# Second stage tile by tile, near columns in PSUM, and one block for all three stages of a deformable convolution

**Trace summary.** One profiled execution on the slowest core, in us unless ns is written; L12 is line 12 of the kernel. 1 busy time (PEld: TensorE's weight loads), 2 busy tenths in 40 slices (PEclk: granted clock), 3 DMA queues, 4 the chain that ended last, 5 costly groups with the idle time before them and its releaser, 6 DMA issues.

```text
span 3430.3 us, 53262 instructions
## 1 busy us (share of the span) xinstructions
PE 3101.4 (90%) x15660; PEld 2498.8 (73%) x15660; DVE 2844.4 (83%) x5155; ACT 2369.5 (69%) x4490; POOL 2395.6 (70%) x1701
## 2 busy tenths in 40 slices
PE   6996777775899999999999999999999999999999
PEld 6995444342688778777777787777778788787789
DVE  6545777784888989898888889888889898988987
ACT  4563222222878888787878878788788888887886
POOL 0002656662888888888888888888888888888884
PEclk9997888887899999999999999999999999999999
DMA  9996787785999999999999999999999999999995
GB/s 305 326 342 224 281 295 269 252 282 202 357 347 357 354 351 340 348 340 350 345 339 359 329 358 353 342 357 332 346 343 361 346 355 357 342 363 328 363 361 210
DMA packets 454308, 1124.38 MB, mean 328 GB/s; under 512 B 42797, under 2 KB 199981, under 8 KB 454113
## 3 DMA queue, kind: packets, MB, share of 16 engines
q0 software_dynamic: 244672, 891.09, 70.5%
q1 hardware_dynamic: 121376, 143.90, 12.3%
q10 hardware_dynamic: 88192, 88.61, 7.6%
HBM read 986.42 MB, written 137.04 MB: 328 GB/s over the span
## 4 chain that ended last, share of the span: by engine, by line
DVE 28%; DMA 17%; issue 15%; PE 5%; ACT 4%; POOL 3%; DVEq 0%; POOLq 0%; ACTq 0%
DMA gather<-table,plan_in 17%; DVE gather L977 13%; DVE val L984 8%; PE psum_acc L1049 5%; DVE val_lo L991 4%; POOL gather L918 3%; ACT gather L931 2%; DVE z_sb L998 2%; DVE stage L1008 1%; ACT val L938 1%; ACT val_hi L944 1%; PE psum_val L1036 1%; DVEq L975 0%; ACT z_sb L953 0%; POOLq L915 0%
## 5 line engine op out<-in xcount | busy, mean ns | idle before, releaser
L918 POOL DMA_INDIRECT gather<-table,plan_in x1521 | 2076.5, 1365 | 508.0 <-issue 385.2
L977 DVE SCALAR_TENSOR_TENSOR gather<-gather,plan_in 128x512 f32<-128x512 f32 x1521 | 1133.8, 745 | 295.4 <-ACT gather L931 291.4
L931 ACT ACTIVATE gather<-gather,plan_in 128x512 f32<-128x512 f32 x1521 | 1091.7, 718 | 376.9 <-DMA gather<-table,plan_in 360.9
L1049 PE MATMUL psum_acc<-val_hi,w_hi 128*128 128x512 f32 (+2 forms) x3096 | 1239.4, 400 | 21.4 <-ACT z_sb L953 20.9
L1049 PE MATMUL psum_acc<-val_hi,w_lo 128*128 128x512 f32 (+2 forms) x3096 | 1201.6, 388 | 0.0
L1049 PE MATMUL psum_acc<-val_lo,w_hi 128*128 128x512 f32 (+2 forms) x3096 | 1200.7, 388 | 0.0
L938 ACT ACTIVATE val<-gather,plan_in 128x256 f32<-128x256 f32 x1521 | 757.9, 498 | 112.6 <-DVE gather L977 111.6
L984 DVE SCALAR_TENSOR_TENSOR val<-gather,plan_in,val 128x256 f32<-128x256 f32 x1521 | 726.3, 478 | 0.0
L1049 PEld LDWEIGHTS psum_acc<-val_hi,w_hi 128*128 128x128 f32 x3096 | 585.1, 189 | 149.7 <-ACT z_sb L953 46.8
L1049 PEld LDWEIGHTS psum_acc<-val_hi,w_lo 128*128 128x128 f32 x3096 | 583.9, 189 | 119.3
L1049 PEld LDWEIGHTS psum_acc<-val_lo,w_hi 128*128 128x128 f32 x3096 | 585.6, 189 | 102.5
(11 more groups left out here) (74 smaller groups left out, 1883.8 us busy)
## 6 DMA issues: line engine op xcount, KB each, us to landing
stage<-x SPq DMA_DIRECT2D x68, 512.0 KB, 6.9
out<-stage SPq DMA_DIRECT2D x136, 256.0 KB, 5.0
area_a<-x SPq DMA_DIRECT2D x68, 384.0 KB, 6.5
gather<-table,plan_in POOLq DMA_INDIRECT x1521, 6.4
table<-y_stage ACTq DMA_DIRECT2D x26, 896.0 KB, 6.8
table<-area_a ACTq DMA_DIRECT2D x26, 896.0 KB, 6.1
table<-y_stage ACTq DMA_DIRECT2D x26, 768.0 KB, 6.2
table<-area_a ACTq DMA_DIRECT2D x26, 768.0 KB, 13.2
```

The costliest lines, as they stand in the source:

```text
L918: nc.gpsimd.indirect_dma_start(gather2[:, slot(r, i), :], None, table2, bass.IndirectOffsetOnAxis(ap=row.bitcast(u32), axis=0))\
L931: nc.scalar.activation(near, near, ACT.Identity, scale=weight(r, i, 0)).then_inc(near_scaled, 1)
L977: nc.vector.scalar_tensor_tensor(out=near, in0=gather2[:, slot(r, i), 2 * C_MID:4 * C_MID], scalar=weight(r, i, 1), in1=near, op0=ALU.mult ...
L1049: last = nc.tensor.matmul(psum_acc[:, oc, 0:n], a[:, w, oc * P:(oc + 1) * P], b[:, r % VALS, kt, 0:n], start=(w == 0 and a is w2_hi and b ...
```

**Old kernel.**

| what | value |
|---|---|
| time, median of 3 runs (lowest to highest) | 3430.75 us (3412.89 to 3433.0) |
| the profiled execution: its time, its span | 3432.14 us, 3430.3 us |
| PE busy, share of the span | 3101.4 us, 90% |
| DVE busy | 2844.4 us, 83% |
| ACT busy | 2369.5 us, 69% |
| POOL busy | 2395.6 us, 70% |
| DMA | 1124.38 MB, 328 GB/s over the span |
| chain that ended last | DVE 28%, DMA 17%, issue 15%, PE 5%, ACT 4%, POOL 3% |

**Task.**

```python
def _dcnv2(x, w_off, b_off, w, b, k, pad):
    P = k * k
    om = lax.conv_general_dilated(x, w_off, (1, 1), [(pad, pad), (pad, pad)]) + b_off[None, :, None, None]
    oy, ox = (om[:, :P], om[:, P:2 * P])
    mask = jax.nn.sigmoid(om[:, 2 * P:])
    sy = oy + base_y[None]   # base_y, base_x: the pixel plus the tap's shift
    sx = ox + base_x[None]
    val = _bilinear(x, sy, sx) * mask[:, None]
    return jnp.einsum('ncphw,ocp->nohw', val, w.reshape(w.shape[0], C, P)) + b[None, :, None, None]

h = _bn_lrelu(_dcnv2(x, w_off1, b_off1, w1, b1, 1, 0), g1, bb1, m1, v1)
h = _bn_lrelu(_dcnv2(h, w_off2, b_off2, w2, b2, 3, 1), g2, bb2, m2, v2)
return x + h
```

**Change tried.** The three stages become functions whose parts run one after the other in a single block, on a shared area of SBUF and of PSUM. In the second stage, ScalarE scales the two near columns of a tile (512 values) into PSUM, and VectorE adds the far columns (512 values) to them, then the upper and the lower line (256 each), and applies the leaky ReLU, in an order that goes tile by tile; h has two buffers instead of one. TensorE convolves a band in three parts, spread over tiles. The plan of a chunk is split between VectorE (`place`, `modulate`) and ScalarE (`hats`), and the pixel grid with the tap shifts comes from memory. The first eight gathers of the second and of the third stage may start before the table they read is all written (they are given its first rows alone). The samples of the third stage's first two taps are computed while the second stage drains. In the third stage the near columns go to two buffers in PSUM, `psum_val` has one buffer instead of two, `val_hi` and `val_lo` two instead of three, and TensorE multiplies a tap one tap after it transposed it, not two.

```diff
-        val_hi = sb("val_hi", [P, VALS, KT2, BLOCK_PX], f32r)
-        val_lo = sb("val_lo", [P, VALS, KT2, BLOCK_PX], f32r)
+        val_hi = sb("val_hi", [P, 2, KT2, BLOCK_PX], f32r)
+        val_lo = sb("val_lo", [P, 2, KT2, BLOCK_PX], f32r)
...
+        B_SIZE = SLOTS * 4 * C_MID + Q_SIZE
+        C_SIZE = 4265
+        Y_SIZE = CHUNK * C_MID
+        G_SIZE = 2 * (CHUNK + 1) * 2 * TAPS
+        AT_Y = B_SIZE
+        AT_A = AT_Y + Y_SIZE
+        AT_C = AT_A + A_SIZE
+        AT_G = AT_C + C_SIZE
+        arena = sb("arena", [P, AT_G + G_SIZE])
...
+        y_stage = h_other = arena[:, AT_Y:AT_Y + Y_SIZE].rearrange("p (t c) -> p t c", t=CHUNK)
...
+        psum_acc = psum_t[:, 0:4 * 512].rearrange("p (k n) -> p k n", k=KT1)
+        psum_val = psum_t[:, 4 * 512:6 * 512].rearrange("p (k n) -> p k n", k=KT2)
+        psum_near = psum_t[:, 6 * 512:8 * 512].rearrange("p (v n) -> p v n", v=NEARS)
+
+        bias_psum = psum_t[:, 7 * 512:7 * 512 + C_MID]
...
+        def load_plan(sp, s):
+            n, t = SUPER_TILES[s], FIRST_TILE[s]
+            sp.dma_start(plan_in[:, s % 2, 0:n, :], plan2[:, t + 1:t + 1 + n, :]).then_inc(plan_loaded[s % 2], 16)
...
+                act.wait_ge(w1_scaled, 1)
+                nc.scalar.activation(bias_psum, bias1, ACT.Copy).then_inc(bias_ready, 1)
...
+            def near_bank(t):
+                at = 512 * (5 + t % 2)
+                return psum_t[:, at:at + 2 * C_MID]
...
+                    if t == 0:
+
+                        pool.wait_ge(w2_split, SLABS)
+                        pool.wait_ge(chain1, PLAN_STEPS_1)
+                        for half in range(2):
+                            pool.wait_ge(table1_written[half], (FIRST_CHUNKS + 1) * 32)
+                    if t == SLOTS:
+
+                        pool.wait_ge(chain1, 2 * PLAN_STEPS_1)
+                        for half in range(2):
+                            pool.wait_ge(table1_written[half], (CHUNKS + 1) * 32)
                     if t >= SLOTS:
-                        pool.wait_ge(sampled, t + 1 - SLOTS)
+                        pool.wait_ge(sampled1, t + 1 - SLOTS)
...
+                pe.wait_ge(const_ready, 1)
+                for t in range(TILES + DRAIN):
+                    if t < TILES:
+                        transpose_h(t)
+                    if t == last_tile(BAND_COUNT - 1) + PLACED:
+                        begin_transpose()
+                    for nth in range(3):
+                        if t - 3 - nth in BAND_AT:
+                            convolve(BAND_AT[t - 3 - nth], nth)
+                    if t - PLACED in BAND_AT:
+                        turn(BAND_AT[t - PLACED])
+
+                pe.wait_ge(chain2, (CHUNKS - 1) * (CHAIN + 1) + 1)
+                pe.wait_ge(gate_ready, CHUNKS)
...
+            def on_scalar(act, begin_unit, begin_upper):
+                def near(t):
+                    act.wait_ge(gathered[t % SLOTS], (t // SLOTS + 1) * 16)
+                    if t >= 2:
+                        act.wait_ge(lines_ready, t - 1)
+                    nc.scalar.activation(near_bank(t), gather1[:, t % SLOTS, 0:2 * C_MID], ACT.Identity,
+                                         scale=weights1[:, 0, t:t + 1]).then_inc(near_scaled, 1)
...
+                def hats(c):
+
+                    n = plan_tiles(c)
+                    act.wait_ge(chain2, c * (CHAIN + 1) + 5)
+                    if c:
+                        act.wait_ge(plan_written, c * 16)
+                    nc.scalar.activation(wide(hat_near, n), wide(spot, n), ACT.Abs).then_inc(hat_half, 1)
+                    nc.scalar.activation(wide(hat_far, n), wide(spot, n), ACT.Abs,
+                                         bias=minus_one[:, 0:1]).then_inc(hat_half, 1)
+                    for v, hat in enumerate((hat_near, hat_far)):
+                        act.wait_ge(hat_half, 2 * c + v + 1)
+                        nc.scalar.activation(planned(c, n, v), axis(hat, n, 1), ACT.Relu,
+                                             scale=-1.0, bias=plus_one[:, 0:1])
+                        last = nc.scalar.activation(axis(hat, n, 0), axis(hat, n, 0), ACT.Relu,
+                                                    scale=-1.0, bias=plus_one[:, 0:1])
+                    last.then_inc(hat_ready, 1)
...
+                    if 0 <= t - TILES - 1 < BEGUN:
+
+                        if t == TILES + 1:
+                            act.wait_ge(lines_ready, TILES)
+                            act.wait_ge(upper_added, TILES)
+                        begin_unit(t - TILES - 1)
+                begin_upper()
+                modulation(CHUNKS - 1)
+                hats(CHUNKS - 1)
...
+                def add_far(t):
+                    dve.wait_ge(near_scaled, t + 1)
+                    nc.vector.scalar_tensor_tensor(
+                        out=gather1[:, t % SLOTS, 0:2 * C_MID], in0=gather1[:, t % SLOTS, 2 * C_MID:4 * C_MID],
+                        scalar=weights1[:, 1, t:t + 1], in1=near_bank(t), op0=ALU.mult, op1=ALU.add)\
+                        .then_inc(lines_ready, 1)
...
+                    dve.wait_ge(lines_ready, t + 1)
+                    nc.vector.scalar_tensor_tensor(
+                        out=h_buf(c)[:, j, :], in0=gather1[:, t % SLOTS, 0:C_MID],
+                        scalar=weights1[:, 2, t:t + 1], in1=bias_psum, op0=ALU.mult, op1=ALU.add)\
+                        .then_inc(upper_added, 1)
...
+                def add_lower(t):
+                    dve.wait_ge(upper_added, t + 1)
+                    v = h_buf(t // CHUNK)[:, t % CHUNK, :]
+                    nc.vector.scalar_tensor_tensor(
+                        out=v, in0=gather1[:, t % SLOTS, C_MID:2 * C_MID],
+                        scalar=weights1[:, 3, t:t + 1], in1=v, op0=ALU.mult, op1=ALU.add)\
+                        .then_inc(sampled1, 1)
+
+                def activate(t):
+                    c, j = divmod(t, CHUNK)
+                    dve.wait_ge(sampled1, t + 1)
+                    v = h_buf(c)[:, j, :]
+                    nc.vector.scalar_tensor_tensor(out=v, in0=v, scalar=SLOPE, in1=v,
+                                                   op0=ALU.mult, op1=ALU.max).then_inc(h_ready, 1)
...
+                def place(c):
+
+                    n, at = plan_tiles(c), c * (CHAIN + 1)
+                    s, k = wide(spot, n), wide(corner, n)
+                    dve.wait_ge(gate_ready, c + 1)
+                    dve.wait_ge(grid_loaded[c % 2], (c // 2 + 1) * 16)
                     if c:
+                        dve.wait_ge(hat_ready, c)
                         dve.wait_ge(plan_written, c * 16)
-                    dve.wait_ge(turned, min((c + 1) * len(BANDS), CHUNKS * len(BANDS) + 1))
-                    steps = [0]
-
-                    def link_in_chunk(ins):
-                        steps[0] += 1
-                        ins.then_inc(chain, 1)
-                        dve.wait_ge(chain, c * PLAN_STEPS_2 + steps[0])
-
-                    sample_plan(dve, link_in_chunk, gate_ready, om_ready, tiles, TAPS, off_bank(c)[:, 0:tiles, 0:N_OFF],
-                                c * CHUNK, lambda q: plan_sb[:, 0:tiles, q * TAPS:(q + 1) * TAPS],
-                                plan_sb[:, 0:tiles, 4 * TAPS:PLAN].bitcast(u32), c + 1, base=0)
-                    assert steps[0] == PLAN_STEPS_2, steps
-
-                for c in range(CHUNKS):
-                    for b in range(len(BLOCKS)):
-                        sample_h(c, b)
-                        if b == 2 and c:
-                            plan_chunk(c - 1, CHUNK)
-                plan_chunk(CHUNKS - 1, CHUNK)
-                plan_chunk(CHUNKS, 1)
-
-
-        early.close()
-        psum_acc = ctx.enter_context(nc.psum_tensor("psum_acc", [P, KT1, BLOCK_PX], f32))
-        psum_val = ctx.enter_context(nc.psum_tensor("psum_val", [P, 2, KT2, BLOCK_PX], f32))
-        gather2 = sb("gather2", [P, GATHERS, 4 * C_MID])
-        val = sb("val", [P, VALS, GROUP_TILES, C_MID])
-        plan_in = sb("plan_in", [P, 2, GROUP_TILES, PLAN])
-        stage = sb("stage", [P, 2, KT1, BLOCK_PX])
-        z_sb = sb("z_sb", [P, KT1, BLOCK_PX])
-
-        with ExitStack() as phase:
-            def sem(name):
-                return phase.enter_context(nc.semaphore(name))
-
-            plan_loaded = [sem(f"plan_loaded_{b}") for b in range(2)]
+                    link(nc.vector.tensor_tensor(s, offs[:, 0:n, 0:2 * TAPS], grid_sb[:, c % 2, 0:n, :], ALU.add), at + 1)
+                    link(nc.vector.tensor_scalar(k, s, 0.0, float(HEIGHT - 1), ALU.max, ALU.min), at + 2)
+                    link(nc.vector.tensor_scalar(k, k, -0.5, ROUND, ALU.add, ALU.add), at + 3)
+                    link(nc.vector.tensor_scalar(k, k, ROUND, None, ALU.subtract), at + 4)
+                    link(nc.vector.tensor_tensor(s, s, k, ALU.subtract), at + 5)
+                    link(nc.vector.scalar_tensor_tensor(out=axis(corner, n, 0), in0=axis(corner, n, 0),
```

(173 more changed lines are left out.)

564 lines of the change are left out of this document (268 added, 296 removed).

**Outcome.** The edit saved 6.7% of the run time.

The changed kernel takes 3198.48 us (median of 8 runs, 3193.16 to 3208.07) against 3430.8 us before (8 runs): a ratio of 0.9329, 95% interval 0.9305 to 0.9353. It is 232 us faster, which is more than the range allowed. Every ratio in this text is to the kernel before, run beside the kernel in question.

What follows compares the result with a forecast made beforehand. The prediction saw no full engine in the second stage, only waiting, and the third paced by DMA beside TensorE. Savings of 85 + 30 + 5 + 10 = 130 us gave 3300 us, range 3225 to 3375 us.

Steps and rivals of the forecast that it cites:

- four terms: Whole kernel: 85 us from the second stage, 30 and 5 us at the two borders, 10 us from the third stage.
- The pace of the second stage: Second stage: less waiting brings a tile from 2.96 to 2.45 us, so 169 tiles save about 85 us.
- three limits: Second stage: VectorE (1.95 us and some plan), TensorE and DMA all lie near 2.2 us a tile after the change.
- The 5 us for early gathers: First border, into the second stage: gathers that start early should save 5 us.
- The third stage: Third stage: paced by DMA (0.94 busy, 348 GB/s) beside TensorE, gathers keep their bytes; 10 us saved over 387 taps.
- The thinner pipeline: Third stage: it costs some slack, counted within the 10 us saved there.
- a loss of 0.4 us a tap: Third stage, one psum_val buffer and one tap of distance: 387 taps would cost 155 us, 3455 us; slower given chance 0.07.
- The drain: Border from second to third stage: samples and gathers of the first two taps hidden there save about 30 of 64 us.

**Why the prediction was wrong: the right direction, two terms too small.**

The forecast was 3300 us, in a range from 3225 to 3375 us; the kernel takes 3198.48 us. Its sum had four terms, 130 us together. The traces give 222.8 us.

**The main cause of the measured outcome** is that the second stage got 116.4 us shorter, from 500.5 to 384.1 us between its first gather and its last h. It needs the new order by tile and the second h buffer together. With the second h buffer alone, added to the kernel before, the stage took 482.9 us, 17.6 us less, and the kernel 3413.8 us, 16 us less. With everything of the change but the second h buffer, the stage took 463.5 us, 37.0 us less than before, and the whole kernel 3290.04 us, 92 us more than the changed one. With both, VectorE's wait for the store of h goes (65.9 us before) and does not come back as a wait for gathers, as it did when only the buffer was added (from 14.5 to 80.8 us). The near columns and the bias in PSUM have no part in it: with both back in SBUF in this stage the kernel took 3202.73 us. How the 37.0 us divide between lighter VectorE work (2.30 to 1.96 us a tile), the plan moved to ScalarE and gathers issued in time was not separated.

**The pace of the second stage was mis-sized.** The prediction saw three limits (VectorE, TensorE, DMA) near 2.2 us a tile, took 2.45 us, and so saved 85 us. From VectorE's first pass to the last h the stage went from 496.6 to 366.9 us: 129.7 us, at 2.17 us a tile. No row stood for the 0.25 us of waiting that the prediction added: VectorE paces the stage, with 1.78 us of samples a tile, about 0.2 us of plan and 0.2 us of waits. VectorE's samples had been put at 1.95 us, with 0.75 us for the pass of 512 values; the next pass starts 0.65 us after it, since its listed time overlaps the next pass by 0.09 us, and the four passes of a tile come every 1.78 us. TensorE's 2.1 us a tile was read at a granted clock of 0.84; now the clock is 0.94 and its busy time 1.85 us a tile. The 5 us for early gathers were about right: the first gather comes 16.4 us earlier, but VectorE's first pass only 3.2 us.

**The third stage was mis-sized most**: 10 us were forecast, 67.7 us measured. The prediction called it paced by DMA beside TensorE, since DMA was 0.94 busy and the bytes stay, and saw in the near columns in PSUM only some traffic taken from SBUF. This is the step that failed. The stage was not at DMA's limit: it now moves 358 GB/s, 348 before, with the same bytes a tap. Its gathers came late because GpSimd issued them late: ScalarE waited 282.6 us in 2000 us for them before, and not at all now. Two parts of the change act on that. One is the near columns in PSUM, with which the issue fell from 1376 to 999 ns. With them back in SBUF the issue took 1345 ns, the stage 25.0 us more (2509.1 us) and the kernel 3228.74 us. With VectorE alone reading SBUF (the near columns unscaled), the issue took 1356 ns and the stage 2520.7 us; with ScalarE alone writing there, 997 ns and 2484.1 us, just as in the changed kernel. The other part is the order, below. A row was at hand: an issue listed at 1376 ns, with no releaser but itself, beside issues of 0.94 us at the start of the stage, when VectorE was idle.

**The thinner pipeline was taken for a cost** ("costs some slack"), and a loss of 0.4 us a tap by it was named as the way to end slower. It was a gain, and the larger part of the stage's. With the new order of the third stage alone in the kernel before (a tap multiplied one tap after it is transposed), the kernel took 3374.8 us, 55 us less, and the stage 2500.3 us, 51.5 us less. That and the 25.0 us of the near columns are 76.5 us, 8.8 us more than the stage gained; whether the two overlap or something else in the change costs 8.8 us is open. Fewer taps in flight cost nothing. I read this from two times: TensorE's 24 products of a tap take 5.5 us, the two passes that make the next tap's halves 1.0 and 1.2 us. Why the order gains is known only in part: in 2000 us VectorE waited 215.5 us for near columns of gathers before, and 67.7 us with the new order, while the mean issue hardly moved (1378 to 1342 ns).

**The drain was close**: 30 us forecast, 22.4 us measured (63.7 to 41.3 us). TensorE's last idle stretch in it is still about 20 us, because the gathers after the first eight wait for the last plan and start at 708.2 us.

**What to carry to other kernels.**

If VectorE combines gathered data while GpSimd issues indirect DMAs, give its passes at most one SBUF input (the other from PSUM), or let a pass that does so come at least as often as a gather is due. It pays only where gathers are late: in the third stage it was worth 25 us, in the second nothing. Read the mean time of an issue in each stage against its time when VectorE is idle, and ask who waits for the gathers. When a wait is removed, ask which releaser stands right behind it: the second buffer alone was worth 16 us, and 92 us once the gathers came in time. And where several limits come out near each other, let the range reach down to the limit, and add no margin that no row supports.

**What the runs showed of the hardware.**

The issue of an indirect DMA of 128 rows took 0.94 us with VectorE idle and up to 3.27 us (third stage) or 5.45 us (second stage, the kernel before with two h buffers) beside gap-free VectorE passes of 0.4 to 0.7 us each: it can be held over many passes in a row, not only for the one under way. A DMA share of 0.94 was not the end of DMA: the same kind of gathers went from 348 to 358 GB/s in the third stage, and in the second, with its table writes, executions with a share of 0.99 to 1.02 moved from 369 to 382 GB/s. And an input in PSUM did not make the pass itself faster: 741 against 745 ns.
